# A graph attention kernel: the self-loop product moves from GpSimd to VectorE

**Profiler page.** How to read it: one execution, slowest core, us unless ns; L and a number is a source line. 1 busy time by engine, 2 the same in 40 slices (tenths; PEclk the granted TensorE clock), 3 DMA queues, 4 the chain that set the end, 5 groups by cost and what they waited for, 6 DMA issues and landing times. The chain is left out here.

```text
span 5850.6 us, 93788 instructions
## 1 busy us (share of the span) xinstructions
PE 3861.4 (66%) x24052; PEld 3053.7 (52%) x24052; DVE 3948.4 (67%) x12963; ACT 2215.6 (38%) x4427; POOL 3925.9 (67%) x3644
## 2 busy tenths in 40 slices
PE   5888888888885777671333320002999979888886
PEld 4666666666664666661333310002999975444443
DVE  5777777777776787776877754446766656666564
ACT  3444444444443555551222210001656543333332
POOL 4766666666665888865777727773656557777776
PEclk9999999999998888885555555555999989999998
DMA  3444444444443444433545425552655543333332
GB/s 115 160 151 148 151 157 152 149 152 151 156 148 112 137 134 136 134 125 94 161 156 159 156 89 158 156 156 74 192 172 180 179 144 98 97 96 94 94 94 64
DMA packets 521562, 794.18 MB, mean 136 GB/s; under 512 B 97195, under 2 KB 251325, under 8 KB 521308
## 3 DMA queue, kind: packets, MB, share of 16 engines
q1 hardware_dynamic: 420524, 637.27, 33.1%
q0 software_dynamic: 100800, 154.29, 9.8%
HBM read 371.40 MB, written 427.98 MB: 137 GB/s over the span
## 5 line engine op out<-in xcount | busy, mean ns | idle before, releaser
L833 POOL DMA_INDIRECT a_src<-in_x,k_src_i x392 | 567.8, 1448 | 159.7 <-issue 111.0
L1617 POOL TENSOR_TENSOR c_z<-c_sd,c_al 128x512 f32<-128x512 f32 x392 | 435.4, 1143 | 346.5 <-DVEq L1715 206.2
L466 POOL DMA_INDIRECT d_xd<-in_x,k_dst_i x392 | 375.4, 958 | 392.4 <-DMA slot_x<-d_xd 249.3
L833 POOL DMA_INDIRECT a_src<-table,k_gsrc_i x392 | 409.5, 1045 | 122.5 <-issue 106.3
L1380 POOL DMA_INDIRECT w_src<-table,k_gsrc_i x392 | 393.8, 1005 | 119.5 <-issue 119.5
L1887 POOL DMA_INDIRECT out_rows<-e_fin,k_first_i x392 | 387.1, 987 | 128.9 <-issue 118.0
L471 POOL DMA_INDIRECT node_row<-k_slot_i,k_scat_i x392 | 386.9, 987 | 119.6 <-issue 119.6
L1880 POOL DMA_INDIRECT e_src<-table,k_gsrc_i x392 | 381.9, 974 | 119.5 <-issue 118.9
L477 POOL DMA_INDIRECT k_gsrc_i<-node_row,k_src_i x392 | 373.9, 954 | 119.6 <-issue 119.6
L924 PE MATMUL a_pO<-k_ident,a_r 128*128 128x128 f32 x392 | 107.6, 431 | 504.2 <-ACT a_r L989 483.9
L1639 PE MATMUL c_pm<-k_W,c_zT 128*128 128x128 f32 x3136 | 420.2, 278 | 0.0
(11 more groups left out here) (409 smaller groups left out, 11931.6 us busy)
## 6 DMA issues: line engine op xcount, KB each, us to landing
table<-d_r SPq DMA_DIRECT2D x196, 288.0 KB
table<-a_r SPq DMA_DIRECT2D x98, 576.0 KB, 4.6
slot_state<-a_o SPq DMA_DIRECT2D x98, 544.0 KB, 2.9
d_x<-in_x SPq DMA_DIRECT2D x200, 256.0 KB, 3.9
table<-d_x SPq DMA_DIRECT2D x196, 256.0 KB
out_rows<-d_fin SPq DMA_DIRECT2D x196, 256.0 KB
slot_x<-d_xd SPq DMA_DIRECT2D x98, 256.0 KB, 3.9
a_dst<-slot_x SPq DMA_DIRECT2D x49, 512.0 KB, 5.8
```

Source lines behind the costliest of these rows:

```text
L466: g.indirect_dma_start(xd[i][:, t, :], None, A["x"][:, :], bass.IndirectOffsetOnAxis(ap=K["dst_i"][:, n * G + t:n * G + t + 1], axis=0)).t ...
L833: g.indirect_dma_start(S[i][:, t, :], None, rows[:, :], bass.IndirectOffsetOnAxis(ap=idx[:, col:col + 1], axis=0)).then_inc(arrived[i][b], 16)
L1617: nc.gpsimd.tensor_tensor(z[b][t][:, :, :], sd[i][:, t, :].unsqueeze(1).to_broadcast([P, H, P]), al[b][:, t, :].unsqueeze(2).to_broadcast( ...
```

**Timings so far.**

| | layer 1 | layer 2 |
|---|---|---|
| first to last last-product of the sums (L1086), us | 1859.7 to 2626.6 | 2720.9 to 3409.9 |
| one gather on GpSimd (L833), mean ns | 1448 | 1045 |
| own product on GpSimd (L845), median ns | 1979 | 1965 |
| granted TensorE clock, 2000 to 2200 us and 2900 to 3000 us | 0.88 | 0.50 |
| GpSimd busy in the same stretches | 170.77 of 200 us | 72.42 of 100 us |
| VectorE busy in the same stretches | 160.72 of 200 us | 77.48 of 100 us |
| first eviction of `dproj` in a slot to the second, two slots | 5.37 us (2255.01, 2260.38), 8.09 us (2223.30, 2231.39) | |

**Computes.**

```python
src = concatenate([edge_index[0], arange(n)])      # the self loops
dst = concatenate([edge_index[1], arange(n)])
xp = (x @ W).reshape(n, H, C)
e  = leaky_relu(a_src[src] + a_dst[dst], 0.2)
m  = segment_max(e, dst); ex = exp(e - m[dst]); s = segment_sum(ex, dst)
out = segment_sum(xp[src] * (ex / s[dst])[:, :, None], dst) + bias
h = relu(out)                                      # layers 1 and 2
```

**Modification.** GpSimd's `weigh_self` is gone, and GpSimd only gathers. VectorE makes the product inside `sums`, behind the scan and ahead of the two additions, after the waits that GpSimd had made, and signals `selfed` behind a drain. Who waits for `selfed` stays as it was.

```diff
-                def weigh_self(n):
-                    i, c = n % LAP, n % 2
-                    if n >= LAP:
-                        g.wait_ge(st_stored[i], n // LAP * 16)
-                        g.wait_ge(h_done, (n - LAP) * 2 + 2)
-                    if not own_layer:
-                        g.wait_ge(d_in[i], n // LAP * 16 + 16)
-                    g.wait_ge(self_exp, n + 1)
-                    own = dp_rows[c][:, :, 0:P] if own_layer else D[i][:, :, :]
-                    nc.gpsimd.tensor_tensor(o[i][:, :, 0:P].rearrange("p t (h c) -> p t h c", h=H),
-                                            own.rearrange("p t (h c) -> p t h c", h=H),
-                                            ws_of[c][:, :, :].rearrange("p h t -> p t h").unsqueeze(3).to_broadcast([P, R, H, C]),
-                                            ALU.mult).then_inc(selfed, 1)
-
-                for n in range(ITERS + 3):
-                    if n >= 3:
-                        weigh_self(n - 3)
-                    if n < ITERS:
-                        gather(n)
+                for n in range(ITERS):
+                    gather(n)
...
                     rows_of = o[i][:, :, 0:P].rearrange("p t (h c) -> p t h c", h=H)
-                    v.wait_ge(selfed, n + 1)
+                    if later(n, LAP):
+                        v.wait_ge(st_stored[i], turns(j, k, LAP) * 16)
+                        v.sem_inc(v_tick, 1)
+                        v.wait_ge(h_done, n * 2 + (2 - 2 * LAP))
+                        v.sem_inc(v_tick, 1)
+                    if not own_layer:
+                        v.wait_ge(d_in[i], turns(j, k, LAP) * 16 + 16)
+                        v.sem_inc(v_tick, 1)
+                    own = dp_rows[c][:, :, 0:P] if own_layer else D[i][:, :, :]
+                    nc.vector.tensor_tensor(rows_of, own.rearrange("p t (h c) -> p t h c", h=H),
+                                            ws.rearrange("p h t -> p t h").unsqueeze(3).to_broadcast([P, R, H, C]), ALU.mult)
+                    v.drain().then_inc(selfed, 1)
                     nc.vector.tensor_tensor(den, acc[:, :, :, C:C + 1].rearrange("p t h a -> p t (h a)"), ws.rearrange("p h t -> p t h"), ALU.add)
                     nc.vector.tensor_tensor(rows_of, rows_of, acc[:, :, :, 0:C], ALU.add)
```

**Outcome.** New time over old: 1.0231, so slower.

The kernel with the change takes 5975.0 us in the median of four runs (5967.05 to 5984.02), against 5838.39 us before: a ratio of 1.0231, with a 95% interval of 1.0204 to 1.0258. The profiled execution has a span of 5982.2 us, 131.6 us more than before, and its mean granted TensorE clock is 0.824.

The account below looks back on a forecast made before the run. Layer 2 was taken as bound by VectorE's sums and ScalarE's slot, layer 1, set by GpSimd before, by a closing loop through the projections' eviction; +69 and +46 us summed to +115 us: 5950 us, range 5900 to 6010.

Parts of the forecast that it names:

- Direction, and the total: Whole kernel: slower, 5950 us, range 5900 to 6010; chance 0.91 of slower by over 0.2%.
- Layer 2 is a ring through VectorE's sums, and the product adds its full length to it: Layer 2: VectorE's sums and ScalarE's slot bound each 14.35 us slot; the new product adds 49 x 1.4 = +69 us.
- The price of the product, 1.4 us: VectorE, both layers: one 128x1024 product behind the scan, with its drain and extra waits, costs 1.4 us.
- Layer 1's ring closes: Layer 1: eviction waits for the late product, through weights and sums; slot 15.8 us at full clock, 16.9 average, +46 us.
- GpSimd's gathers alone would allow 14.6 us: Layer 1: without the product on GpSimd, its gathers would leave a slot of about 14.6 us.
- The other side, a slack ring and about 5807 us: Layer 1 set by gathers at 14.0 us: -97 us, layer 2 +69, about 5807 us; faster by over 0.2%: 0.06.
- two undersized terms: The forecast's two additions: +46 us in layer 1 and +69 us in layer 2.

**Why the prediction was right, and where its sizes were off.**

The main cause of the slowdown is a ring, a closed loop of waits, that the move closed in layer 1, and beside it a longer ring in layer 2. In layer 1 ScalarE may evict the projections of slot n only when the own product of slot n-2 is done, and there are two buffers. On GpSimd that product was done early: in 700 us the eviction waited for it seven times, 15.6 us in all. Behind VectorE's scan it comes late, and the eviction waited 39 times, 204.8 us in all. A slot became eviction, weights, sums up to the product, eviction: 17.92 us instead of 15.98. With four buffers for the own projections, and the product still on VectorE behind the scan, the slot fell to 14.59 us and the kernel to 5821.11 us. With two buffers and the product moved ahead of the message product and the scan it was 14.59 us and 5807.46 us. VectorE did the same work in all three. The kernel before took 5843.72 us beside them, but the two layers took 1550.2 us in it, 1554.8 with four buffers and 1547.5 with the early product: the ring is the whole loss of layer 1, and what makes the two kernels faster than before lies outside the layers.

Point by point:

- **Direction, and the total.** The forecast was 5950 us with a range of 5900 to 6010; 5975.0 us was measured. Slower was right, for the reason given.
- **Layer 2 is a ring through VectorE's sums, and the product adds its full length to it: right, and slightly undersized.** 14.35 us a slot became 15.89, +74 us where +69 was forecast. With the change in layer 2 alone the slot was 15.90 us and the kernel 5886.32 us. Product, drain and waits are 1.8 us there (next point), and the slot grew by 1.54; where the other 0.2 us went isn't settled.
- **The price of the product, 1.4 us: undersized.** The instruction is 1.23 us and with its drain 1.34 us, as the reciprocal product of the same size had suggested. But waits on semaphores, each with its increment, behind the scan's drain held VectorE for 0.3 us more in layer 1 (two waits) and 0.4 us more in layer 2 (three). With these waits put between the scan and its drain this went away, and the kernel took 5935.81 us. The Trainium skill, VectorE: DVE Perf Modes, section "The DRAIN you can't avoid", reports that semaphores between chained copies cost nothing extra; here, with waits behind an explicit drain, the rows show 0.3 to 0.4 us.
- **Layer 1's ring closes: right; its length, 16.9 us, was undersized by 1.0 us.** This is the term that missed most: +93 us where +46 was forecast. Of the ring, 10.7 us are the parts outside the two evictions, where 10.4 had been counted; the difference is the waits. From the first eviction to the second are 7.4 us in the mean of the slots, where the sum had room for 6.5, between 5.4 at full clock and 8.1 at low clock; the prediction didn't say how it weighed the two. The ring itself makes TensorE idle for about 6 us in each slot, and what comes next begins at the low level: eight matmuls took 2.02 us after a gap of 5.88 us, and 1.09 us in a busy stretch. The granted clock in 2000 to 2400 us fell from 0.87 to 0.84, and with four buffers, the ring open, it was 0.92. The ring that the forecast foresaw makes the idle stretch a fixed part of every slot.
- **GpSimd's gathers alone would allow 14.6 us: met, in part by luck.** Layer 1 reached 14.59 us in both kernels with the ring open, and in 700 us of each GpSimd waited for 0.6 us at most. But the prediction's own terms, eight gathers of 1.45 us and 0.3 us between them, are 14.0 us, the figure that it used for its other side; it gave no reason for 14.6. The gathers grew to 1.50 us in the mean with four buffers. One that starts beside the moved product took 1.35 us, where one with VectorE at no long instruction took 0.95.
- **The other side, a slack ring and about 5807 us.** The kernel with the early product took 5807.46 us, but not by that sum: layer 1 gained 67 us and not 97, layer 2 lost 67, and 32 us came from outside the two layers. That the totals agree is chance.
- **Not foreseen: 29 us given back in the combine stage, which comes after attention layer 3's gathers.** Its code is the same, but it took 675.1 us instead of 704.2, and 680.6 us with layer 2 alone changed. Five pauses of VectorE ahead of the accumulation, 2.4 to 2.6 us each, are gone. Fewer waits of TensorE and a higher clock go with it: before, TensorE was idle for 31.4 us of the stage and busy for 672.8 at a granted clock of 0.97; with four buffers 15.2 us idle and 660.7 busy at 1.00. Why a changed program in layer 2 removes the pauses isn't settled; that it is where VectorE's instructions lie was not tested. Without this the total would have been some 29 us higher, about 6004 us, just inside the range: two undersized terms (47 and 5 us) and this gift (29 us) partly cancelled.

**What to carry to other kernels.**

When an operation moves to another engine, list who waits for its completion and how many buffers lie between, and lay the new completion time into those waits: here the signal had been early on GpSimd and became the last link of a two-buffer ring on VectorE. An operation that frees a buffer belongs as early in its engine's slot as its inputs allow: with the product ahead of the scan the two layers took 1547.5 us instead of 1713.7, and 1550.2 before the change. So the best place on VectorE wins back the loss, and the move itself gains next to nothing, as layer 1 gains what layer 2 loses. Waits that are long satisfied go under a running instruction, not behind its drain.

**What the runs showed of the hardware.**

Satisfied waits with increments behind a drain hold VectorE: from the end of the scan to the next instruction passed 0.08 us without one, 0.19 us with one, 0.38 us with two and 0.50 us with three (medians). With all of them between the instruction and its drain it was 0.08 us again.

A gather's time on GpSimd depends on where VectorE's operands lie. In layer 1 the scan reads factors and messages from SBUF, and the gather beside it took 2.52 us (from 2212.18 us). In layer 2 the scan takes its factors from PSUM, and the gathers beside it are short; the gather beside the addition of two SBUF tensors is long again. It holds in every slot: gathers that start during the scan took 2.51 to 2.53 us in layer 1 and 0.94 to 0.95 us in layer 2, and those that start during the product with the reciprocals, which lie in SBUF in layer 1 and in PSUM in layer 2, took 1.45 to 1.54 us and 0.94 to 0.95 us. The timeline of the kernel with the change, layer 2:

```profile
3005.67 2.63 DVE L1057 TENSOR_TENSOR_SCAN a_sums<-a_spread,a_msg 128x1188 f32<-128x1188 f32 x1
...
3005.85 0.94 POOL L833 DMA_INDIRECT a_src<-table,k_gsrc_i  x1 [4.98 <-DVEq L1054]
3007.09 0.94 POOL L833 DMA_INDIRECT a_src<-table,k_gsrc_i  x1 [0.30 <-issue]
...
3010.28 1.98 DVE L1075 TENSOR_TENSOR a_o<-a_o,a_sums 128x1024 f32<-128x1024 f32 x1
...
3011.15 1.93 POOL L833 DMA_INDIRECT a_src<-table,k_gsrc_i  x1 [0.31 <-issue]
```

The Trainium skill, GPSIMD Engine Reference, Specifications, states that GpSimd's SBUF interfaces are shared with VectorE, with contention when a VectorE instruction has two SBUF inputs; these rows agree, 2.52 against 0.94 us. The moved product has two SBUF inputs too, and the gathers that start during it took 1.35 us in the mean in layer 1; with the ring open they still allowed a slot of 14.59 us.
